# Moments of round two ahead of the split, and maxima one and a half pairs ahead of the scores

**Profiler page.** One profiled execution on the slowest core, in us unless ns is written; L12 is line 12 of the kernel. 1 busy time (PEld: TensorE's weight loads), 2 busy tenths in 40 slices (PEclk: granted clock), 3 DMA queues, 4 the chain that ended last, 5 costly groups with the idle time before them and its releaser, 6 DMA issues. The chain is left out here.

```text
span 1690.2 us, 37195 instructions
## 1 busy us (share of the span) xinstructions
PE 1459.6 (86%) x14376; PEld 600.2 (36%) x14376; DVE 1351.2 (80%) x2077; ACT 1152.6 (68%) x2334; POOL 319.6 (19%) x676
## 2 busy tenths in 40 slices
PE   3469999999999799999566999999999999997465
PEld 2235555555555444344221222222222222233332
DVE  3757888888888555674767999999999999966866
ACT  3417888888887434344232999999999999985243
POOL 4411222222222200010220112112211211220100
PEclk9759999999999699999865999999999999999777
DMA  4341111111121200000433101101111111101000
GB/s 99 107 118 31 39 40 39 38 37 38 55 58 29 56 1 1 1 1 14 68 62 45 25 25 34 27 25 30 31 25 27 40 45 37 29 8 52 25 0 25
DMA packets 103316, 62.91 MB, mean 37 GB/s; under 512 B 73408, under 2 KB 79632, under 8 KB 103152
## 3 DMA queue, kind: packets, MB, share of 16 engines
q1 hardware_dynamic: 91760, 52.73, 12.2%
q0 software_dynamic: 9808, 6.66, 2.0%
q10 hardware_dynamic: 1584, 1.26, 0.3%
HBM read 39.84 MB, written 19.92 MB: 35 GB/s over the span
## 5 line engine op out<-in xcount | busy, mean ns | idle before, releaser
L1032 DVE TENSOR_REDUCE negm<-wide 128x1 f32<-128x1024 f32 (+3 forms) x896 | 942.1, 1105 | 108.5 <-PE wide L1270 81.4
L717 ACT ACTIVATE Pr<-bank 128x512 f32<-128x512 f32 (+3 forms) x1792 | 893.7, 552 | 120.6 <-PE bank L1270 56.1
L1344 PE MATMUL bank<-Pr,Vop 128*32 128x256 f32 (+1 forms) x6912 | 549.6, 378 | 26.9 <-ACT cst L725 26.3
L1290 PE MATMUL wide<-Kop,Qop 48*128 48x512 bf16 (+3 forms) x1792 | 527.1, 374 | 45.4 <-DVE negm L1032 38.2
L1322 PE MATMUL bank<-Qop,Kop 51*128 51x512 bf16 (+3 forms) x1984 | 537.1, 344 | 13.2 <-issue 6.9
L1322 PEld LDWEIGHTS bank<-Qop,Kop 51*128 51x128 bf16 x1984 | 138.8, 93 | 337.0 <-ACT Pr L717 259.8
L1344 PEld LDWEIGHTS bank<-Pr,Vop 128*32 128x32 f32 x6912 | 142.6, 108 | 262.8 <-ACT Pr L717 122.4
L591 POOL DMA_DIRECT2D ctxT<-cst x256 | 139.6, 559 | 158.6 <-ACT cst L725 157.4
L1290 PEld LDWEIGHTS wide<-Kop,Qop 48*128 48x128 bf16 x1792 | 118.7, 94 | 90.5 <-DVE negm L1032 64.6
L561 POOL TENSOR_TENSOR mp<-negm,nought 128x16 bf16<-128x16 f32 x64 | 13.8, 215 | 722.9 <-DVE negm L1032 722.9
L1270 PE MATMUL bank<-corner,corner_eye 64*128 64x64 bf16 x1024 | 110.1, 191 | 0.0
(11 more groups left out here) (260 smaller groups left out, 1407.8 us busy)
## 6 DMA issues: line engine op xcount, KB each, us to landing
ctxT<-cst POOLq DMA_DIRECT2D x256, 18.0 KB, 2.1
scr_0q<-parts SPq DMA_DIRECT2D x4, 768.0 KB, 3.9
scr_0k<-parts SPq DMA_DIRECT2D x4, 768.0 KB, 5.3
Qop<-scr_0q SPq DMA_DIRECT2D x64, 48.0 KB
Kop<-scr_0k SPq DMA_DIRECT2D x64, 48.0 KB
parts<-ctxT SPq DMA_DIRECT2D x12, 256.0 KB, 3.4
parts<-rden SPq DMA_DIRECT2D x12, 256.0 KB, 3.6
scr_1q<-parts SPq DMA_DIRECT2D x64, 48.0 KB, 2.2
```

What stands on the lines that cost most here:

```text
L717: act.activation(by_head(Pr[kt % 4])[:, a, c:c + n], at.bank[e][:, 0:n], ACT.Exp)\
L1032: dve.tensor_reduce(negm[u % 2][:, heads[0]:heads[-1] + 1, qt], src, AX.X, ALU.max, negate=True)\
L1290: last = pe.matmul(w[:, 0:m], Qop[u][rows, tok(qt)], Kop[u][rows, c:c + m], start=True, stop=not diag)
L1344: last = pe.matmul(pv[32 * k:32 * k + 32, lo * P:hi * P], Vop[u][:, kt, a, :], by_head(Pr[kt % 4])[:, a, c:c + (hi - lo) * P], start=kt == ...
```

**Old kernel.**

- time, median of 3 runs: 1694.78 us
- the profiled execution's own time: 1692.04 us
- its span in the profile: 1690.2 us
- TensorE busy (PE): 1459.6 us, 86%
- VectorE busy (DVE): 1351.2 us, 80%
- ScalarE busy (ACT): 1152.6 us, 68%
- GpSimd busy (POOL): 319.6 us, 19%
- L1032, reduction of the maxima: 942.1 us, 896 of 1105 ns
- L717, exponentials: 893.7 us, 1792 of 552 ns
- mean granted clock of TensorE: 0.927

**Computes.**

```python
x = x + _layernorm(_L0_attn_ref(_layernorm(x), ...))   # causal, 16 heads of 8
x = x + _layernorm(_L0_ffn_ref(_layernorm(x), ...))    # mixture of 16 experts
x = x + _layernorm(_L1_attn_ref(_layernorm(x), ...))   # not causal, 16 heads of 8
x = x + _layernorm(_L1_ffn_ref(_layernorm(x), ...))

# L0 attention
logits = jnp.einsum('bhqd,bhkd->bhqk', q, k) * scale
logits = jnp.where(causal_mask, neg, logits)
logits = logits - jnp.max(logits, axis=-1, keepdims=True)
e = jnp.exp(logits)
attn = e / jnp.sum(e, axis=-1, keepdims=True)
out = jnp.einsum('bhqk,bhkd->bhqd', attn, v)
```

**Change tried.** Two parts. In the input stage VectorE computes the moments and the normalized tiles of both rounds first and splits both rounds afterwards, and ScalarE's evacuation waits for each half of the store by a semaphore of its own. In both attentions the maxima lead by one and a half pairs: in key tiles 0 to 3 of pair p those of the second half of pair p + 1 are computed, in key tiles 4 to 7 those of the first half of pair p + 2, and the turn follows key tile 5. The causal order of the query tiles is 3, 2, 1, 0, 7, 6, 5, 4 in place of 7 to 0. Before the first score one and a half pairs of maxima are computed instead of two, and TensorE's work on the later weights moves from the second pair's maxima to the first pair's. GpSimd stores the sums ahead of its split of the maxima, and the residual sum ahead of the last store of reciprocals but one.

```diff
@@ -240,15 +240,16 @@
                 s.stored = signal(f"{name}_stored", 2 * stores * 16, 16)
 
         spA = Split("spA", RB)
-
-        TURN = 2
+        a_half = [signal(f"a_half{bb}", 2 * 16) for bb in range(RB)]
+
+        TURN = 5
         LOADS = 4 * len(QPARTS)
 
         class Attention:
             def __init__(s, name, causal, scr, ctxT, rden):
                 s.causal, s.scr, s.ctxT, s.rden = causal, scr, ctxT, rden
 
-                s.m_order = list(range(TB))[::-1 if causal else 1]
+                s.m_order = [(TB // 2 - 1 - k) % TB for k in range(TB)] if causal else list(range(TB))
 
 
                 s.steps, s.width = [], []
@@ -397,7 +398,7 @@
                 sp.wait_ge(spA.third.handle, spA.third.at(it, 2 * (bb + 1)))
                 for side in range(2):
                     dst = scr[0][side][bass.ds((it * RB + bb) * H, H)].rearrange("h d j t -> (h d) j t")
-                    sp.dma_start(dst, parts[:, :, side, bb * T:(bb + 1) * T]).then_inc(spA.stored.handle, 16)
+                    sp.dma_start(dst, parts[:, :, side, bb * T:(bb + 1) * T]).then_inc(a_half[bb].handle, 16)
 
             def store_shuffled(sp, it):
 
...
...
@@ -483,22 +492,21 @@
                 sp.wait_ge(pj.ctx.handle, pj.ctx.at(1, 0))
                 project_load_all(sp, pj, at, 1)
 
-            with sp.Fori(0, ROUNDS - 1) as it:
-                for bb in range(RB):
-                    store_parts(sp, it, bb)
-            load_first(sp, at1, spA.stored)
+            for bb in range(RB):
+                store_parts(sp, 0, bb)
+            load_first(sp, at1)
             for bb in range(RB):
                 store_parts(sp, ROUNDS - 1, bb)
             sp.dma_start(wg[:], A["L0_ffn_experts_wg"].rearrange("e d i -> d e i")).then_inc(experts_in.handle, 16)
             sp.dma_start(wu[:], A["L0_ffn_experts_wu"].rearrange("e d i -> d e i")).then_inc(experts_in.handle, 16)
             sp.dma_start(wd[:], A["L0_ffn_experts_wd"].rearrange("(q e) i d -> (e i) q d", e=2)).then_inc(experts_in.handle, 16)
-            attention_dma(sp, at1, spA.stored, pj1)
+            attention_dma(sp, at1, pj1)
 
             for it in range(ROUNDS - 1):
                 store_shuffled(sp, it)
-            load_first(sp, at2, spB.stored)
+            load_first(sp, at2)
             store_shuffled(sp, ROUNDS - 1)
-            attention_dma(sp, at2, spB.stored, pj2)
+            attention_dma(sp, at2, pj2)
             ov = out.rearrange("b (t p) d -> p (b t) d", p=P)
 
             def store_out(sp, it):
@@ -596,17 +604,18 @@
                 split_maxima(0, 0)
                 for p in range(PAIRS):
                     it, u = divmod(p, RING)
-                    if p + 1 < PAIRS:
-                        split_maxima(p + 1, (p + 1) % 2)
                     if p:
                         store(p - 1)
                         if p + RING - 1 < PAIRS:
                             stage(p + RING - 1)
+                    if p + 1 < PAIRS:
+                        split_maxima(p + 1, (p + 1) % 2)
                     if it and u == 1:
                         sums_in(it - 1)
-                    if it and u == 3:
+                    if it and u == 3 and p + 1 < PAIRS:
                         reciprocals_out(it - 1)
                 add_branch(pool, pj.norm, pj.added, 0)
+                reciprocals_out(PAIRS // RING - 2)
                 store(PAIRS - 1)
                 sums_in(PAIRS // RING - 1)
                 reciprocals_out(PAIRS // RING - 1)
@@ -750,18 +759,25 @@
 
 
             act.wait_ge(const_made.handle, 1)
-            with act.Fori(0, ROUNDS) as it:
-                norm(act, nA, it, lambda j: xr(it, j), xn_tile)
-                turn_copy(act, tA, it)
-                act.wait_ge(spA.stored.handle, spA.stored.at(it, 0))
+            def evacuate(act, it):
+
                 for u in range(CH):
                     act.wait_ge(a_proj.handle, a_proj.at(it, u + 1))
+                    if it and u % 2 == 0:
+                        act.wait_ge(a_half[u // 2].handle, a_half[u // 2].at(it, 0))
                     o = 0 if u % 2 == 0 else 3
                     for side, s in ((0, SCALE), (1, 1.0)):
                         act.activation(qk[:, side, cols(u)], bank[o + side], ACT.Copy, scale=s)
                         last = act.activation(parts[:, 0, side, cols(u)], bank[o + side], ACT.Copy, scale=s)
                     last.then_inc(a_first.handle, 1)
                     values_copy(act, it, u, bank[o + 2], a_evac)
+
+            norm(act, nA, 0, lambda j: xr(0, j), xn_tile)
+            turn_copy(act, tA, 0)
+            evacuate(act, 0)
+            norm(act, nA, 1, lambda j: xr(1, j), xn_tile)
+            turn_copy(act, tA, 1)
+            evacuate(act, 1)
 
             act.wait_ge(ffn_t_done.handle, 1)
             act.activation(flbT[:, 0:4, :], bank[0][0:R, :], ACT.Copy).then_inc(ffn_t_copied.handle, 1)
@@ -1071,13 +1087,19 @@
 
 
             dve.wait_ge(const_made.handle, 1)
-            with dve.Fori(0, ROUNDS) as it:
+            for it in range(ROUNDS):
                 def come(u):
                     if u == 0:
                         dve.wait_ge(x_in.handle, x_in.at(it, 16))
                         dve.memset(v1[:], 0.0)
 
-                norm(dve, nA, it, lambda j: xr(it, j), xn_tile, come)
+                for i, _ in enumerate(moments(dve, nA, it, lambda j: xr(it, j), come)):
+                    if it and i == CH - 1:
+                        dve.wait_ge(tA.turned.handle, tA.turned.at(0, CH))
+                for j in range(HALF):
+                    dve.tensor_scalar(xn_tile(j), xr(it, j), rstd[:, j:j + 1], nmr[:, j:j + 1], ALU.mult, ALU.add)\
+                        .then_inc(nA.done[0].handle, 1)
+            for it in range(ROUNDS):
                 split(dve, spA, it, a_first)
             def enter_first(dve, pj, nm):
 
@@ -1352,37 +1374,37 @@
                     for half in range(2):
                         scores(p, u, kt, 1 - a, half, last_pair)
                         if ahead is not None:
-                            maxima(*ahead, kt, a, half)
-
-                def pair(it, u, ahead, ahead_next, last):
-
-                    p = it * RING + u
-                    later = lambda n: (it + (u + n) // RING, (u + n) % RING)
-                    second = later(2) if ahead else None
-                    third = later(3) if ahead_next else None
+                            maxima(*ahead, (kt + TB // 2) % TB, a, half)
+
+                def pair(p):
+
+                    u, last = p % RING, p == PAIRS - 1
+                    beyond = lambda n: divmod(p + n, RING) if p + n < PAIRS else None
                     for kt in range(TB):
+                        side = beyond(1 if kt < TB // 2 else 2)
+                        if kt == TB // 2 and side is not None:
+                            s = at.loaded[side[1]]
+                            pe.wait_ge(s.handle, s.at(side[0], 16 * LOADS))
                         if kt:
-                            side_by_side(p, u, kt, 0, second, last)
+                            side_by_side(p, u, kt, 0, side, last)
                             weigh(p, u, kt - 1, 0)
                         elif p:
                             weigh(p - 1, (u - 1) % RING, TB - 1, 0)
-                        side_by_side(p, u, kt, 1, second, last)
+                        side_by_side(p, u, kt, 1, side, last)
                         if kt:
                             weigh(p, u, kt - 1, 1)
                         elif p:
                             weigh(p - 1, (u - 1) % RING, TB - 1, 1)
-                        if p == PAIRS - 2 and kt < 2:
-                            if kt == 0:
+                        if p == PAIRS - 2 and kt in (TB // 2 + 1, TB // 2 + 2):
+                            if kt == TB // 2 + 1:
                                 pe.wait_ge(at.mx_done.handle, at.mx_done.at(PAIRS - 1, at.n_units))
-                            project_out(pj, 0, w, range(2 * kt, 2 * kt + 2))
+                            c = 2 * (kt - TB // 2 - 1)
+                            project_out(pj, 0, w, range(c, c + 2))
                         if kt == TURN and not last:
                             turn_maxima(p + 1, (u + 1) % 2, at.exp_done.at(p, at.before[None] + 1))
-                    if third is not None:
-                        s = at.loaded[third[1]]
-                        pe.wait_ge(s.handle, s.at(third[0], 16 * LOADS))
                     if not last:
                         pe.wait_ge(at.mrow_ready.handle, at.mrow_ready.at(p + 1, 32))
-                        side_by_side(p + 1, (u + 1) % RING, 0, 0, third)
+                        side_by_side(p + 1, (u + 1) % RING, 0, 0, beyond(2))
                     else:
                         weigh(p, u, TB - 1, 0)
                         weigh(p, u, TB - 1, 1)
@@ -1390,18 +1412,18 @@
                 for u in range(2):
                     s = at.loaded[u]
                     pe.wait_ge(s.handle, s.at(0, 16 * LOADS))
```

(28 more changed lines are left out.)

**Effect.** New time over old: 1.0304, so slower.

The changed kernel takes 1743.99 us, the median of 4 runs (1739.07 to 1760.01), against 1694.80 us before (median of 4): the medians give a ratio of 1.029, the single runs 1.0304 with a 95% interval of 1.0244 to 1.0364. It is slower. The profiled execution took 1748.43 us itself, with a span of 1746.6 us (before: 1692.04 and 1690.2). The four runs lie in the order of their mean granted clock: 1739.07 at 0.911, 1739.55 at 0.910, 1748.43 at 0.905 and 1760.01 at 0.896.

What follows compares the result with a forecast made beforehand. TensorE was taken to set the pace in the first layer's attention, VectorE in the second's. The sum 1694.8 - 15 (start) - 4 (second layer) + 65 (causal stops) = 1741 gave a forecast of 1740 us, range 1708 to 1764, slower at 0.85.

Steps and rivals of the forecast that it cites:

- The start: Before the first score: second round's transposes freed up to 12.5 us, half a pair of maxima saved; 15 us gain taken.
- The stop: Causal pair boundaries: chain of 3.9 us less 1.8 us of work stops TensorE 2.1 us at each of 31, 65 us.
- The strongest way to the other side: Causal layer: ScalarE and VectorE catch up, TensorE then runs without short waits, stops cost nothing: 1676 us; faster given 0.11.
- The second layer: Second attention: scores start half a pair (9 us) earlier, the tail's normalization takes back about half: 4 us gain, no stops.

**Why the prediction was right.**

The forecast was 1740 us and slower; 1743.99 us was measured, against 1694.80 before, and 56.4 us more in the profiled span. The main cause is what it named: in the causal layer a pair's first score waits for the maxima's rows, because their turn comes behind key tile 5 and only two small key tiles are left to hide the chain behind it. With the turn one key tile earlier, and nothing else changed, the kernel took 1684.05 us; with it one key tile later, 1805.61 us. That the number came within 4 us is luck: the stops were put at 65 us and cost 43, and a loss of clock behind them, some 30 us, was not in the sum. With the stops at their measured size and everything else as forecast the sum would have been 1694.8 - 15 - 4 + 43 = 1719 us, 25 us short.

- **The start, 15 us of gain: right in size.** The first score came 15.9 us earlier, at 105.87 us instead of 121.80; the second round's transposes ran 12.6 us earlier, as forecast (47.99 for 60.58 us). With the input stage's part alone, the maxima as before, it came at 108.32, so most of it is that part, which alone gives 1680.49 us against 1693.11. The half pair of maxima that is saved ahead of the first score gave only 2.4 us of it. It brought the turn forward by 6.4 us (98.06 for 104.42 us), but the turned maxima then waited for SyncE's queue, which was still issuing loads of the experts' weights:

```profile
98.40 0.27 ACT L714 ACTIVATE mst<-bank 48x128 bf16<-48x128 f32 x1 [0.94 <-PE bank L1322]
98.86 2.10 SPq L502 DMA_DIRECT2D wd<-in_L_ffn_experts_wd  x1
101.08 1.77 SPq L434 DMA_DIRECT2D Qop<-mst  x2
105.87 0.60 PE L1344 MATMUL bank<-Qop,Kop 51*128 51x512 bf16 x1 [6.05 <-DMA Qop<-mst]
```

- **The stop, 2.1 us at each of 31 boundaries: too large.** It was put at a chain of 3.9 us less 1.8 us of work. Both ends were off: the 3.9 us were read at the kernel's start, and in the steady stage the chain is 3.40 us; the work beside it is 3.40 - 1.42 = 2.0 us. At the start the granted clock was low (0.54 from 118 to 131.8 us before the change), but the turn itself was only 0.06 us longer there, and 0.4 of the 0.5 us lie between the issue of the first transfer and the score (3.23 for 2.83 us); why is open. The stop is 1.43 us (38.5 us in 27 records), and a pair with the clock kept up is 15.01 - 13.61 = 1.40 us longer: 31 x 1.40 = 43 us, not 65.
- **The clock: left out.** The forecast took TensorE's clock as given. In fact it falls behind many of the stops: in 60 us windows of the causal layer from 180 to 540 us it was 1.00 before and 0.83 to 0.97 after, and the product that took 0.39 us took 0.61 a microsecond after a stop. With the stops filled by products that nobody reads, the clock was 1.00 again and the time 1718.02 us, 26 us less; per pair it is 15.99 - 15.01 = 0.98 us, 31 x 0.98 = 30 us (the profiled executions, whose pairs these are, differ by 32.4 us). Together the two costs are 31 x 2.38 = 74 us, near the 71.2 us by which the causal attention grew.
- **The strongest way to the other side, that ScalarE and VectorE catch up in a stop and TensorE then runs through: did not happen.** The others' spare time gave nothing back: with the clock kept up by idle products, a pair is longer by the whole of the stop (1.40 for 1.43 us).
- **The second layer, 4 us of gain (scores 9 us earlier by the saved half pair, half of it given back at the end): wrong.** From the transposes behind the first attention to the first score of the second the kernel gained 1.4 us, not 9, and the second attention itself took 3.7 us more. In the three other kernels with the same lead the first gain was 2.3 to 4.2 us and the second attention took 2.1 to 2.2 us more. The half pair of maxima that was saved was not what the first score waited for. In the kernel after, the turned maxima were copied at 956.22 us, but SyncE's queue still issued the second round's stores, and sent the maxima's rows 1.5 us behind the last of them:

```profile
968.39 0.63 SPq L411 DMA_DIRECT2D scr_1k<-parts  x1
970.50 1.61 SPq L434 DMA_DIRECT2D Qop<-mst  x2
973.35 0.60 PE L1344 MATMUL bank<-Qop,Kop 51*128 51x512 bf16 x1 [11.28 <-DMA Qop<-mst]
```

  Before, the last of these stores went out at 910.97 us, ahead of the copy at 916.13. In the steady stage the chain has room, as forecast: TensorE has no wait for the maxima's rows there, and pairs last 18.45 us as before, but for every fourth, which lasts 18.72. Why the fourth is longer was not tried.

The Trainium skill, TensorE: Matmul & The Clock Gate, in its section "HAM oscillation — how this bites in real kernels", tells of a kernel whose every tile waits for a transfer and then starts at the low clock, so that the wait is paid twice. This case's traces agree: the clock was at 0.50 from 445.1 us on, behind a stop of 1.42 us. The waits in that kernel last 3 to 5 us and the clock is low behind each; here it fell behind 18 of 29 stops of mostly 1.4 us. By that page a boundary costs more than its stop; here that is 2.38 us for 1.43.

The Trainium skill, DMA: Bandwidth & Descriptors, in its section "Anatomy of one DMA — SWDGE (gpsimd) path", puts the fixed cost of a transfer that GpSimd issues at about 2.0 us, most of it the confirmation that the data have landed. Here the transfers are issued by SyncE's queue: two issues took 1.57 us from 441.19 on, so that the second began about 0.8 us behind the first, and the score ran at 444.02, 2.0 us after that. The size is the same; that most of it is the confirmation is not shown by any run here.

**What to carry to other kernels.**

When a step is moved later to shorten the lead, measure its whole chain in the steady stage, up to the instruction that waits for it, and compare it with the work that is left beside it: at the small end of a triangular loop two tiles hid 2 us, while two full tiles of the second layer last 4.6 us and left no stop. A stop of TensorE in a loop that it limits costs more than its length, since the clock may fall behind it; look at the granted clock and at the length of one kind of product on both sides of a stop. Work that is saved ahead of a transfer gains little when the queue that sends the transfer is still busy with others: the saved half pair of maxima met a busy queue at the start of both attentions. And when two changes are made together, time each alone: here one gained 12.6 us and the other lost some 62 to 64.

**What the hardware showed.**

After 18 of 29 stops of mostly 1.4 us the granted clock fell from 2.4 to 1.2 GHz, behind 11 of them for some 6 to 7 us and behind 7 for some 3 us, and after the other 11 it did not: pairs of 15.0, 15.7 and 17.1 us stand side by side in one execution. What decides between them is open. The runs of that kernel spread over 1739 to 1760 us, in the order of their mean clock, where the kernel with the stops filled kept within 3.3 us; with the turn one key tile later, stops of 2.16 us and the clock at 0.79 to 0.86, they kept within 3.8 us, so a low clock alone does not make the spread. Stops of 0.20 to 0.53 us, in the kernel with the turn one key tile earlier, left the clock at 1.00 in every window of 60 us from 120 to 540 us. Five products that nobody reads, 1.1 us of them in each stop, gave back 26 us.
